# Expert attention: softmax sums moved by transfers instead of transposes, and a new order of work for each engine

## What was changed

- `vs` holds, for each head, every column of v followed by a column of ones, 32 columns. The sums of the softmax thus come out beside every feature, in the odd rows of the result.
- `turn_out` and `turn_norm` are gone. After the copy to SBUF, a transfer brings the even rows (the products) to `nd`, and another one row of sums of each head to `sums`, laid over 64 partitions. VectorE inverts `sums` once for eight heads (`invert`), a transfer puts the result into a tensor in DRAM (`keep`), two transfers bring it back repeated for the 16 features of each head (`spread`), and GpSimd multiplies and adds the bias (`norm`).
- The rows of the output weights and of the v bias are reordered on the host to suit.
- ScalarE reads each projection once, into `raw`; GpSimd makes the high part from it (`project_high`) and the low part (`split_low`). `parts` has two slots in place of four.
- The three copies of a split row go to partitions three apart, where they went to blocks of 16.
- The loads of `wv` and `wo` are issued behind the first transfer of sums of a pair, that of `wqk` in a step of its own.
- Steps for one engine have names of their own, so that PLAN, one list now, sets a separate order for each engine. Slots of PSUM follow the order of the list.

```diff
-PLAN = {
-    0: (("values", -1, 13), ("turn_out", -1, 2),),
...
+PLAN = (
+    ("split_low", 0, 0), ("split_low", 0, 1), ("move_max", -1, 1), ("spread", -2, 1),
+    ("maxima", 1, 15), ("values", 0, 4), ("attend", 0, 15),
+    ("maxima", 1, 16), ("values", 0, 5), ("norm", -3, 1), ("attend", 0, 16),
...
+    ("maxima", 2, 14), ("project", 3, 3, 2), ("project", 3, 3, 3), ("attend", 1, 14),
+)
...
-        vs = [sc.sb(f"vs{i}", [P, TB, HE, DH + 1]) for i in range(2)]
+        vs = [sc.sb(f"vs{i}", [P, TB, HE, DH, 2]) for i in range(2)]
...
-                                dst[half + g * DH:half + (g + 1) * DH, c * HC // 2:(c + 1) * HC // 2, :].bitcast(F32),
-                                parts[half:half + HALF, 2 * c + a, part, :].bitcast(F32)).then_inc(qk_moved[c], 16)
+                                dst[half + g:half + SPLIT_ROWS:3, c * HC // 2:(c + 1) * HC // 2, :].bitcast(F32),
+                                parts[half:half + HALF, a, part, :].bitcast(F32)).then_inc(qk_moved[c], 16)
...
+            def move_out(r, m, g):
+                if m >= 1 and g % 2 == 0:
+                    r.wait(normed, row_count, m - 1, g // 2)
+                r.wait(out_taken, sum_count, m, g)
+                sp.dma_start(nd[g // 2][g % 2::2, 0, :], out_sb[0::2, :]).then_inc(out_moved, 16)
+                sp.dma_start(sums[g // 2][32 * (g % 2):32 * (g % 2) + 32, :], out_sb[1::32, :]).then_inc(out_moved, 16)
...
+                    load(wv[(m // B + 1) % 2], io["e_v"][m // B + 1], wv_in)
+                    load(wo[(m // B + 1) % 2], io["e_o"][m // B + 1], wo_in)
+            def keep(r, m, c):
+                r.wait(inverse, row_count, m, c)
+                sp.dma_start(kept[c].rearrange("h (k n) -> (h k) n", n=S // 8), sums[c][:]).then_inc(inv_kept[c], 16)
+            def spread(r, m, c):
+                r.wait(inv_kept[c], lambda m: 16 * (m + 1), m)
+                for a in range(2):
+                    sp.dma_start(nd[c][a::2, 1, :], bcast(kept[c][G4 * a:G4 * (a + 1), :], 1, DH)).then_inc(inv_moved[c], 16)
...
-                    last = nc.tensor.matmul(OUT[32 * j:32 * j + DH + 1, :], vs[m % 2][:, k, G4 * g + j, :],
-                                            prob[:, k, j, :], start=k == 0, stop=k == TB - 1)
+                    last = nc.tensor.matmul(OUT[32 * j:32 * (j + 1), :],
+                                            vs[m % 2][:, k, G4 * g + j, :, :].rearrange("p d a -> p (d a)"), prob[:, k, j, :], start=k == 0, stop=k == TB - 1)
...
-            def turn_out(r, m, g):
-                shared(r, "turn_out", m, g)
-                r.wait(out_taken, sum_count, m, g)
-                for q in range(TB):
-                    last = nc.tensor.transpose(SH[:, q * P:(q + 1) * P], out_sb[:, q * P:(q + 1) * P], t.ident)
-                last.then_inc(misc_made, 1)
...
-            def turn_norm(r, m, c):
-                shared(r, "turn_norm", m, c)
-                r.wait(normed, lambda m: sum_count(m, 2 * c + 1), m)
-                for q in range(TB):
-                    last = nc.tensor.transpose(SH[:, q * P:(q + 1) * P], on[:, q, c * P:(c + 1) * P], t.ident)
-                last.then_inc(misc_made, 1)
...
-                nc.scalar.activation(parts[:, a, 0, :], SH, ACT.Identity, bias=bias).then_inc(high_ready, 1)
                 nc.scalar.activation(raw[:, a % 2, :], SH, ACT.Identity, bias=bias).then_inc(raw_ready, 1)
...
+            def invert(r, m, c):
+                r.wait(out_moved, lambda m: 32 * sum_count(m, 2 * c + 1), m)
+                nc.vector.reciprocal(sums[c][:], sums[c][:]).then_inc(inverse, 1)
...
+            def project_high(r, m, a):
                 r.wait(raw_ready, project_count, m, a)
+                if a == 2:
+                    r.wait(qk_moved[0], moved_count, m)
+                if a == 0 and m >= 1:
+                    r.wait(qk_moved[1], moved_count, m - 1)
+                nc.gpsimd.tensor_copy(parts[:, a % 2, 0, :], raw[:, a % 2, :]).then_inc(high_ready, 1)
...
+            def norm(r, m, c):
+                r.wait(out_moved, lambda m: 32 * sum_count(m, 2 * c + 1), m)
+                r.wait(inv_moved[c], lambda m: 32 * (m + 1), m)
+                nc.gpsimd.tensor_tensor(nd[c][:, 0, :], nd[c][:, 0, :], nd[c][:, 1, :], ALU.mult).then_inc(quotient, 1)
...
+                nc.gpsimd.tensor_scalar(onT[:, c, :], nd[c][:, 0, :], vb[:, m // B, c:c + 1], None, ALU.add).then_inc(normed, 1)
```

More of the change, by code:

```diff
@@ L746, in round_steps @@
-def round_steps(n):
[L750 to L769, removed]
-    steps = []
[L771 to L775, removed]
-    return steps
@@ L779 @@
-ROUNDS = range(-2, PAIRS + 1)
-MISC = ("turn_out", "row_max", "turn_norm", "project", "add", "project_v")
+PLAN = (
+    ("split_low", 0, 0), ("split_low", 0, 1), ("move_max", -1, 1), ("spread", -2, 1),
+    ("maxima", 1, 15), ("values", 0, 4), ("attend", 0, 15),
+    ("maxima", 1, 16), ("values", 0, 5), ("norm", -3, 1), ("attend", 0, 16),
+    ("maxima", 1, 17), ("values", 0, 6),
+    ("maxima", 1, 18), ("project_taken", 2, 3), ("attend", 0, 17), ("project_high", 0, 2), ("attend", 0, 18),
+    ("values", 0, 7),
+    ("maxima", 1, 19), ("max_split", 1, 0), ("attend", 0, 19), ("add", -1, 0, 0), ("evacuate", 0, 1), ("add", -1, 0, 1),
+    ("add", -1, 0, 2),
+    ("maxima", 1, 20), ("attend", 0, 20),
+    ("maxima", 1, 21), ("add", -1, 0, 3), ("values", 0, 8),
+    ("maxima", 1, 22), ("attend", 0, 21), ("values", 0, 9), ("attend", 0, 22), ("added_up", -1, 0),
+    ("project_high", 0, 3),
+    ("maxima", 1, 23), ("attend", 0, 23), ("values", 0, 10),
+    ("maxima", 1, 24), ("row_max", 1, 0), ("max_taken", 1, 0), ("attend", 0, 24),
+    ("maxima", 1, 25), ("values", 0, 11), ("attend", 0, 25), ("move_out", -1, 0),
+    ("maxima", 1, 26), ("attend", 0, 26), ("evacuate", 0, 2), ("project", 3, 0, 0), ("project", 3, 0, 1),
+    ("project", 3, 0, 2), ("project", 3, 0, 3), ("attend", 0, 27),
+    ("maxima", 1, 27), ("project_taken", 3, 0), ("attend", 0, 28), ("values", 0, 12),
+    ("maxima", 1, 28), ("move_split", 1, 0), ("attend", 0, 29), ("load_qk", 1, 0), ("project", 3, 1, 0),
+    ("project", 3, 1, 1), ("project", 3, 1, 2), ("project", 3, 1, 3), ("split_low", 0, 2), ("attend", 0, 30),
+    ("maxima", 1, 29), ("move_out", -1, 1), ("attend", 0, 31), ("values", 0, 13), ("attend", 1, 0), ("split_low", 0, 3),
+    ("project_taken", 3, 1), ("invert", 0, 0), ("move_max", 0, 0),
+    ("maxima", 1, 30), ("move_out", -1, 2), ("values", 0, 14), ("attend", 1, 1), ("norm", -2, 0),
+    ("maxima", 1, 31), ("attend", 1, 2), ("values", 0, 15), ("project_v", 2, 0, 0), ("evacuate", 0, 3),
+    ("max_split", 1, 1), ("move_split", 1, 1),
+    ("maxima", 2, 0), ("attend", 1, 3),
+    ("maxima", 2, 1), ("project_v", 2, 0, 1), ("project_v", 2, 0, 2), ("values_taken", 2, 0), ("project_v", 2, 0, 3),
+    ("attend", 1, 4),
+    ("maxima", 2, 2),
+    ("maxima", 2, 3), ("max_taken", 1, 1), ("row_max", 1, 1), ("attend", 1, 5), ("values", 1, 0),
+    ("maxima", 2, 4), ("keep", -1, 0), ("attend", 1, 6), ("values_taken", 2, 1), ("move_out", -1, 3),
+    ("maxima", 2, 5), ("project_v", 2, 1, 0), ("project_v", 2, 1, 1), ("project_v", 2, 1, 2), ("project_v", 2, 1, 3),
+    ("maxima", 2, 6), ("spread", -1, 0), ("project_high", 1, 0), ("attend", 1, 7), ("values", 1, 1),
+    ("maxima", 2, 7), ("attend", 1, 8),
+    ("maxima", 2, 8), ("project_high", 1, 1), ("add", -1, 1, 0), ("add", -1, 1, 1), ("add", -1, 1, 2), ("add", -1, 1, 3),
+    ("maxima", 2, 9), ("attend", 1, 9), ("attend", 1, 10), ("values", 1, 2), ("values", 1, 3), ("evacuate", 1, 0),
+    ("keep", -1, 1), ("invert", 0, 1), ("attend", 1, 11), ("added_up", -1, 1),
+    ("maxima", 2, 10),
+    ("maxima", 2, 11), ("project", 3, 2, 0), ("project", 3, 2, 1), ("project", 3, 2, 2), ("project", 3, 2, 3),
+    ("project_taken", 3, 2),
+    ("maxima", 2, 12), ("attend", 1, 12),
+    ("maxima", 2, 13), ("project", 3, 3, 0), ("project", 3, 3, 1), ("attend", 1, 13),
+    ("maxima", 2, 14), ("project", 3, 3, 2), ("project", 3, 3, 3), ("attend", 1, 14),
+)
@@ new lines @@
+ROUTE_BEFORE = {("project", 0, 2, 0): [("route_hidden", None, b) for b in range(B)],
+                ("maxima", 0, 0): [("route_norm", None, None)] + [("route_turn", None, b) for b in range(B)]
+                + [("route_logits", None, None)] + [("route_pick", None, i) for i in range(PICKS)]}
+for b in range(B):
+    ROUTE_BEFORE["maxima", 0, 2 + b] = [("route_gates", None, b)]
+for j in range(T // 2):
+    ROUTE_BEFORE["maxima", 0, 6 + 2 * j] = [("route_bias", None, j)]
+def round_steps(n):
+    steps = []
+    for kind, ahead, *arg in PLAN:
+        step = (kind, n + ahead, *arg)
+        if 0 <= n + ahead < PAIRS:
+            steps += ROUTE_BEFORE.get(step, []) + [step]
+    return steps
@@ L781 @@
+ROUNDS = range(-3, PAIRS + 3)
+MISC = ("row_max", "project", "add", "project_v")
 PIECES = 4
@@ L783 @@
 MISC_AT = {step: i for i, step in enumerate(MISC_LIST)}
-ROUTE_LIST = [s for n in (-2, -1) for s in round_steps(n)
```

(96 more changed lines are left out.)

70 lines of the change are left out of this document (14 added, 56 removed).

## What the kernel has to compute

```python
def expert_step(acc, params):
    qw, qb_, kw, kb_, vw, vb_, ow, ob_, g = params
    q = (x @ qw.T + qb_).reshape(B, S, H, Dh).transpose(0, 2, 1, 3)
    k = (x @ kw.T + kb_).reshape(B, S, H, Dh).transpose(0, 2, 1, 3)
    v = (x @ vw.T + vb_).reshape(B, S, H, Dh).transpose(0, 2, 1, 3)
    scores = jnp.einsum('bhqd,bhkd->bhqk', q, k) * scale
    p = jax.nn.softmax(scores, axis=-1)
    o = jnp.einsum('bhqk,bhkd->bhqd', p, v)
    o = o.transpose(0, 2, 1, 3).reshape(B, S, E) @ ow.T + ob_
    return (acc + o * g[..., None], None)
```

## The kernel as it stood

| | |
|---|---|
| median of 3 runs | 2587.96 us |
| profiled execution, its own time | 2589.3 us |
| its span | 2587.5 us |
| TensorE busy | 2463.2 us, 95% |
| VectorE busy | 1684.6 us, 65% |
| ScalarE busy | 1563.6 us, 60% |
| GpSimd busy | 244.6 us, 9% |
| mean granted TensorE clock | 0.972 |
| transfers | 123.04 MB in 71009 packets |

### One profiled run, no edit

One profiled execution on the slowest core, in us unless ns is written; L12 is line 12 of the kernel. 1 busy time (PEld: TensorE's weight loads), 2 busy tenths in 40 slices (PEclk: granted clock), 3 DMA queues, 4 the chain that ended last, 5 costly groups with the idle time before them and its releaser, 6 DMA issues. The chain is left out here.

```text
span 2587.5 us, 34643 instructions
## 1 busy us (share of the span) xinstructions
PE 2463.2 (95%) x13524; PEld 1201.9 (46%) x13524; DVE 1684.6 (65%) x2271; ACT 1563.6 (60%) x1962; POOL 244.6 (9%) x192
## 2 busy tenths in 40 slices
PE   6978999999999999999999999999999999867999
PEld 3765344444444444444444444444444443346788
DVE  5746766667677667666667666666676677277332
ACT  2431566666666666666666666666666666735543
POOL 2410000000000000000000000000000000003000
PEclk9986899999999999999999999999999999988999
DMA  1023444434344434344334434343443333010000
GB/s 64 1 39 48 59 58 59 55 51 64 55 58 54 66 53 60 51 63 55 51 50 63 55 51 55 59 55 51 55 59 50 51 50 51 2 50 1 1 17 17
DMA packets 71009, 123.04 MB, mean 48 GB/s; under 512 B 15160, under 2 KB 15552, under 8 KB 70464
## 3 DMA queue, kind: packets, MB, share of 16 engines
q1 hardware_dynamic: 70848, 120.83, 32.5%
HBM read 15.92 MB, written 2.10 MB: 7 GB/s over the span
## 5 line engine op out<-in xcount | busy, mean ns | idle before, releaser
L1256 DVE TENSOR_REDUCE experts_nmx<-ps 128x2 f32<-128x1024 f32 x1024 | 1240.2, 1223 | 532.6 <-PE ps L1062 520.7
L1195 ACT ACTIVATE experts_prob<-ps 128x1024 f32<-128x1024 f32 x1024 | 1039.6, 1027 | 538.2 <-PE ps L1074 536.2
L1092 PE MATMUL ps<-experts_prob,experts_vs 128*17 128x512 f32 x4096 | 541.2, 601 | 1.0 <-ACT experts_out_sb L1238 1.0
L1074 PE MATMUL ps<-experts_qs,experts_ks 50*128 50x512 f32 x2048 | 484.3, 470 | 18.2 <-DVE experts_nmx L1256 16.8
L1062 PE MATMUL ps<-experts_ks,experts_qs 48*128 48x512 f32 x2048 | 489.3, 475 | 3.4 <-ACT experts_prob L1195 2.2
L1074 PEld LDWEIGHTS ps<-experts_qs,experts_ks 50*128 50x128 f32 x2048 | 192.3, 185 | 361.5 <-issue 275.1
L1062 PEld LDWEIGHTS ps<-experts_ks,experts_qs 48*128 48x128 f32 x2048 | 194.5, 187 | 314.9 <-issue 273.6
L1388 POOL TENSOR_TENSOR experts_parts<-experts_raw,experts_parts 128x512 fp32r<-128x512 f32 x128 | 163.5, 1278 | 1809.1 <-ACT experts_raw L1210 1455.3
L1127 PE MATMUL ps<-main_xnT,expert_weights_wqk 128*128 128x256 f32 x1024 | 318.3, 420 | 3.8 <-ACT experts_raw L1210 2.7
L1127 PEld LDWEIGHTS ps<-main_xnT,expert_weights_wqk 128*128 128x128 f32 x1024 | 169.0, 191 | 135.0 <-issue 96.6
L1139 PE MATMUL ps<-expert_weights_wv,main_xnT 128*128 128x256 f32 x512 | 166.8, 429 | 0.0
(11 more groups left out here) (184 smaller groups left out, 1682.0 us busy)
## 6 DMA issues: line engine op xcount, KB each, us to landing
experts_qs<-experts_parts SPq DMA_DIRECT2D x384, 128.0 KB, 4.4
experts_ks<-experts_parts SPq DMA_DIRECT2D x384, 128.0 KB, 6.8
expert_weights_wqk<-in_e_qk SPq DMA_DIRECT2D x8, 514.0 KB, 3.4
experts_qs<-experts_nm SPq DMA_DIRECT2D x256, 8.0 KB
main_x<-in_x SPq DMA_DIRECT2D x4, 512.0 KB, 6.4
expert_weights_wv<-in_e_v SPq DMA_DIRECT2D x8, 256.0 KB, 7.2
expert_weights_wo<-in_e_o SPq DMA_DIRECT2D x8, 256.0 KB, 2.6
out_x<-main_x SPq DMA_DIRECT2D x4, 512.0 KB, 2.6
```

Of the source, the lines that this page charges most:

```text
L1074: last = nc.tensor.matmul(pair_of("attend", m, a)[:, j, :], ks[m % 2][rows, 2 * g + p, k * P:(k + 1) * P], qs[m % 2][rows, 2 * g + p, :], ...
L1092: last = nc.tensor.matmul(OUT[32 * j:32 * j + DH + 1, :], vs[m % 2][:, k, G4 * g + j, :], prob[:, k, j, :], start=k == 0, stop=k == TB - 1)
L1195: nc.scalar.activation(prob[:, k, 2 * p:2 * p + 2, :], pair_of("attend", m, a), ACT.Exp, scale=DH ** -0.5)\
L1256: nc.vector.tensor_reduce(nmx[:, q, :, slot], pair_of("maxima", m, a), AX.X, ALU.max, negate=True)\
```

## Measured

Change in run time: -10.7%.

The kernel after takes 2311.59 us (median of 4 runs, 2306.93 to 2321.51); the kernel before took 2588.35 us beside it. The ratio is 0.8935, 95% interval 0.8905 to 0.8964: 277 us less, where 121 were forecast. The profiled execution took 2321.51 us, its span is 2319.7 us. It was the longest of the four.

The account below looks back on a forecast made before the run. The prediction took TensorE to bound the expert stage: 2588 us, less 126 for transposes, less 5 for waits, plus 10 for slack after the last pair, gave 2467 us, between 2430 and 2525.

Parts of the forecast that it names:

- what counts is what leaves its queue: Expert stage: TensorE, busy 397.78 of 400 us, sets the pace, so the gain is the work taken from it, 126 us.
- The projections, scores, values and the output product stay: TensorE's remaining matmuls: claimed to stay, with nothing counted for them, nor for values with 32 weight columns instead of 17.
- ScalarE's relief: ScalarE loses one of two readings of each projection; with the new order this may remove TensorE waits, about 5 us.
- The transposes take 126 us: TensorE's transposes of unnormalised sums (84 us for 512) and normalised heads (42 us for 256) leave, 126 us.
- GpSimd's new work: Projection copies and normalisation: about 256 more operations of roughly 1.3 us, some 490 us in all, not bounding the stage.
- About 10 us more slack after the last pair: Kernel's end: the sums' several transfers in a row are no longer hidden after the last pair, adding about 10 us.
- The other side: Transfer queue delays freeing the sums' one buffer, stalling TensorE 1.3 us at each of 128 head groups: 2633 us; slower, 0.05.

## Review

### Why the prediction was wrong

It forecast 2467 us, 2430 to 2525; measured were 2311.59. Direction right, the gain 2.3 times the forecast one.

- **TensorE sets the pace, and what counts is what leaves its queue.** The first half is right: it was busy for 397.8 of 400 us before and 399.5 after. The second half leaves out what the next step had wrong.
- **"The projections, scores, values and the output product stay", counted as nothing.** This is the step that failed. They stayed, but each cost less, because the new order puts like beside like: a score matmul fell from 236 to 215 ns, a projection from 308 to 258, together 178 us over the kernel. A stretch is a run of matmuls that use the array in one shape: scores half of its rows, values a quarter of its columns, all others the whole. The program of TensorE has 1705 stretches of one array shape in place of 2770. Cutting the products in two in the kernel after, which changes TensorE's order alone and adds 366 stretches, cost 86 us, 0.235 us for each (0.20 by the rates in the steady part of the traces). The prediction took the busy time of a matmul for its own work; some of it was the change of shape ahead of it. It gave the whole new order about 5 us, together with ScalarE's relief. The Trainium skill, TensorEngine Tiling (Array Packing), Key Properties, says that changing the tiling mode, not just the tile, drains TensorE. The cutting in two agrees with it, at 0.20 to 0.235 us a change.
- **The transposes take 126 us, in which TensorE does nothing else.** The work is gone, but by itself it was smaller, and the reading was wrong: the busy times of neighbouring groups overlap (from 600 to 1800 us the nine groups of the kernel before add up to 1372.6 us). From start to start the transposes take 146 ns and not 164, 112 us in all. Put back beside projections, 768 transposes cost 70 us. What they cost in the kernel before beyond that was, as far as the traces show, again the changes: without them, and with all else in place, its program would have 347 stretches fewer. The two readings agree roughly: 70 us of transposes and 1065 fewer stretches at 0.235 us make 320 us, the rates of a pair give (62.7 - 53.3) x 32 = 301.
- **ScalarE's relief and the new order remove waits of TensorE, about 5 us.** Too small. With the second reading of each projection put back (without a reader) the kernel after took 2340.75 us, 29 more. GpSimd's new work was forecast well (busy for some 490 us, measured 496.6) and held up nothing as built.
- **About 10 us more slack after the last pair.** Right mechanism, and 7 us by the trace; but the first maxima also start 13 us later, with a granted clock of 0.60 in place of 0.69 from 200 to 300 us, and both ends together gave back about 33 us.
- **The other side: the queue of transfers stalls TensorE.** It didn't happen as built, but a danger of this kind was real, and another line of the diff kept it off: with the split rows in blocks of 16 partitions again the kernel took 2511.9 us, 200 more. Their transfers then land after 4.3 and 6.8 us in place of 2.8, GpSimd waits for the two slots of split parts, and TensorE for the bank, 4.1 us a pair. The prediction passed over this line.

**The main cause.** TensorE's work for a pair fell from 62.4 to 53.3 us, and with it the time from 62.7 to 53.3. Above all this is fewer changes of array shape, 1065 over the kernel, shown by the 86 us that 366 of them cost when the products were cut in two; the rest is 24 transposes less a pair, and these cost 70 us when put back beside projections. That this became time needed the rest of the change. In the kernel before, with the products grouped (807 stretches fewer), the work fell to 58.8 us a pair, or by 0.14 us for each stretch, but the time only to 2570.45 us, since 3 us a pair became waits for VectorE and ScalarE; with scores spaced out as well, 2563.3. In the kernel after, with the steps that empty the shared bank put straight behind their makers, the whole gain went (2609.33 us); without those of the projections, only 25 us of it. So the place at which ScalarE takes a projection, with GpSimd's splitting behind it, is what the new kernel can't do without.

**What stays open.** Why a change cost 0.14 us in one kernel and 0.20 to 0.235 in the other was not measured. Emptying the shared bank later doesn't help the old kernel: with the products grouped and those steps two score steps later it went to 3456.89 us, with every user of the shared bank waiting for the one before. The new kernel has 10 users of that bank a pair and the old one 16, the six for the sums being gone. That this is what gives the new order its room is argued from the waits; no run isolated it.

### What to carry to other kernels

Where TensorE is saturated, count the changes of array shape in its program, not only its matmuls: divide a group's busy time by its count and compare it with a long stretch of the same matmul; the difference is what grouping may give. Grouping pays only if the engines behind it have work queued for the length of a block and the shared buffers are emptied in time, so look at each engine's order, and at who holds the buffer, before expecting it. Price removed work by putting it back where it would stand, not by its busy time where it stood.

### What the runs showed of the hardware

- A change between matmuls on half the rows, a quarter of the columns and the whole array has no fixed price: 366 more of them cost 86 us, 0.235 us each (0.20 by the steady rates), and 807 fewer took 115 us from TensorE's work in the kernel before, 0.14 us each. The trace shows TensorE busy throughout. From four transposes to a projection, on the same whole array, it took 0.49 us, to a score on half the rows 0.59.
- A transfer of 128 KB within SBUF from 64 partitions into 16 adjacent ones landed after 4.3 and 6.8 us, into 16 that lie three apart after 2.8 us; the DMA engines' share of busy time was 0.51 and 0.26. The Trainium skill, SBUF — State Buffer, section Door 1, says that bandwidth depends on how many of the 16 ports the partitions reach, with four adjacent partitions on one port. By its table 16 adjacent ones reach four ports and 16 three apart reach eight. The trace agrees in direction.
- Values with 32 weight columns cost what they cost with 17: 132 ns each in sequence (378.8 / 2880 and 322.1 / 2448).
